# Shared experts: four activation buffers, the second routing between the steps, weights fetched to freed places

### Which function is being tuned?

```python
x = x + L0_ffn(L0_cond(x))       # pooled attention, then 14 routed (top 2) and 2 shared experts
x = x + L1_ffn(L1_cond(x))       # a matrix per batch row, then 8 routed experts (top 2)

def L0_ffn(x):                   # 32 * 128 tokens of width 128, hidden width 256
    gates = softmax(x @ router_w)
    ...                          # top 2, renormalised to masked
    routed_out = einsum('end,ne->nd', ffn(x, rms_w, w1, w2), masked)
    shared = ffn(x, rms_w_s, w1_s, w2_s).sum(0)
    return routed_out + shared   # ffn: silu(rms_norm(x) * rw @ W1) @ W2
```

### Which lines change?

1. The rounded activations and residuals of every second step (`n // 2 % 2`) go to `ys16`, a view of the idle `y_rows` ring. The rounding waits for the down matmuls two steps back, from n = 4 on.
2. Only ten of the weight splits of layer 0 stand before the first shared step on VectorE. The other six are done in pairs in steps 0 to 2. ScalarE no longer waits for all of them, but in `split_w(e)` for the one whose raw place it writes.
3. The second group's routing stands behind VectorE's step 3, its rank matmul before the down matmuls of step 4 in TensorE's order. Its gates, and ScalarE's exponentials for them, are moved behind the routed tiles of layer 0.
4. The raw weights of layer 1 go first to three places in `xT`, free once the hidden rows are split, and then to the two in `record_ring`. Their fetch waits for `s_hlo`, and from the fourth on for ten splits. The first eight routed records are fetched with fewer waits.
5. The down matmuls alternate between banks 7 and 5 instead of 6 and 7, and the second rank uses bank 4.

```diff
--- before.py
+++ after.py
@@ -134,7 +134,7 @@
 
         def raw1(e):
             k = e % RAWS1
-            return raw1w[:, k, :] if k < 2 else xT[:, (k - 2) * STG:(k - 1) * STG]
+            return xT[:, k * STG:(k + 1) * STG] if k < 3 else raw1w[:, k - 3, :]
 
         wr_late = hT[:, :, :].rearrange("p k t -> p (k t)")[:, 0:WRING // 2 * REC1].rearrange(
             "p (s c) -> p s c", s=WRING // 2)
@@ -228,8 +228,19 @@
         def bank(n):
             return ps[:, n, :]
 
-        def rank_bank(l, g):
-            return bank(7 if l or g else 4)
+        ys16 = ys[:, :, :, :].rearrange("p a h d -> p (a h d)").bitcast(F16).rearrange("p (m c) -> p m c", m=4)
+
+        def shared_hi(n):
+            return ys16[:, n % 2, :] if n // 2 % 2 else hh[:, n % 2, :]
+
+        def shared_lo(n):
+            return ys16[:, 2 + n % 2, :] if n // 2 % 2 else hlo[:, n % 2, :]
+
+        def shared_bank(k):
+            return bank(7 - 2 * (k % 2))
+
+        def rank_bank(l):
+            return bank(7 if l else 4)
 
         def bank16(n):
             return ps[:, n, :].bitcast(F16)
@@ -292,10 +303,10 @@
             sp.dma_start(rec1[1:2, :, DB_AT:DB_AT + D], dbh[:, 1, :]).then_inc(s_dbrow, 16)
 
             sp.wait_ge(s_late, 16 * 10)
-            sp.wait_ge(s_rec0, 10)
+            sp.wait_ge(s_hlo, NQ)
             for e in range(E1):
-                if e == 2:
-                    sp.wait_ge(s_hlo, NQ)
+                if e == 3:
+                    sp.wait_ge(s_rec0, 10)
                 if e >= RAWS1:
                     sp.wait_ge(s_rec1, e - RAWS1 + 1)
                 for k, w in enumerate((gw, uw)):
@@ -326,6 +337,8 @@
                                      s["w"][slot], 16)
                 sp.wait_ge(s_te[l], g + 1)
                 for j in range(WRING):
+                    if l == 0 and g == 0 and j == WRING // 2:
+                        sp.wait_ge(s_sU, ES * NQ)
                     load_record(0, j)
                 loops = (tm - WRING) // WRING
                 with sp.Fori(1, loops + 1) as turn:
@@ -334,12 +347,13 @@
                 for j in range(WRING * (loops + 1), tm):
                     load_record(0, j)
 
+            sp.wait_ge(s_rec1, RAWS1)
+            sp.wait_ge(s_rec0, E0)
+            sp.wait_ge(L[1]["st"][YRING // 2 - 1], 16)
+            for g in range(G):
+                records(0, g)
             sp.wait_ge(s_rec1, E1)
             sp.wait_ge(s_dbrow, 32)
-            sp.wait_ge(L[1]["st"][YRING // 2 - 1], 16)
-            sp.wait_ge(s_sU, ES * NQ)
-            for g in range(G):
-                records(0, g)
             for g in range(G):
                 records(1, g)
             for q in range(NQ):
@@ -507,7 +521,7 @@
 
                 pe.wait_ge(s_oh[l], g + 1)
                 e = NEXP[l]
-                o = rank_bank(l, g)
+                o = rank_bank(l)
                 pe.matmul(o[:, 0:NT * e], ustrict16[:, :], oh16[:, :, 0:e], start=True, stop=False,
                           skip_group_check=True)
                 for t in range(NT):
@@ -564,7 +578,6 @@
             pe.wait_ge(s_rec0, ES)
             for j in range(ES):
                 shared_up(0, j)
-            rank_mm(0, 1)
 
 
             def shared_down(k):
@@ -572,13 +585,13 @@
                 if k >= 2:
                     pe.wait_ge(s_sY, k - 1)
                 for t in range(QB):
-                    o = bank(6 + k % 2)[:, t * D:t * D + D]
+                    o = shared_bank(k)[:, t * D:t * D + D]
                     first = True
                     for j in range(ES):
                         for c in range(FC):
                             at = W2_AT + 2 * D * c
                             w2h, w2l = rec0[:, ER + j, at:at + D], rec0[:, ER + j, at + D:at + 2 * D]
-                            h_, l_ = (v[:, j, c * 512 + t * P:c * 512 + t * P + P] for v in (hh, hlo))
+                            h_, l_ = (v(2 * k + j)[:, c * 512 + t * P:c * 512 + t * P + P] for v in (shared_hi, shared_lo))
                             pe.matmul(o, h_, w2h, start=first, stop=False, skip_group_check=True)
                             pe.matmul(o, h_, w2l, start=False, stop=False, skip_group_check=True)
                             mm = pe.matmul(o, l_, w2h, start=False, stop=(j == ES - 1 and c == FC - 1),
@@ -586,11 +599,12 @@
                             first = False
                 mm.then_inc(s_sD, 1)
 
-            pe.wait_ge(s_idx[0], G)
             for k in range(NQ + 1):
                 if 0 < k < NQ:
                     for j in range(ES):
                         shared_up(k, j)
+                if k == 5:
+                    rank_mm(0, 1)
                 if k >= 1:
                     shared_down(k - 1)
 
@@ -678,6 +692,7 @@
                     step(i)
 
             pe.wait_ge(s_sY, NQ)
+            pe.wait_ge(s_idx[0], G)
             for g in range(G):
                 tiles(0, g)
             pe.wait_ge(s_iscat, 1)
@@ -825,7 +840,6 @@
             route_act(0, 0)
             for i in range(NQ + 2, E0):
                 split0(i)
-            route_act(0, G - 1)
 
             def shared_silu(n):
                 act.wait_ge(s_sU, n + 1)
@@ -835,12 +849,13 @@
                 nc.scalar.activation(hf[:, j, :].rearrange("p (c t) -> p c t", c=FC), ps[:, 2 * j:2 * j + 2, :],
                                      ACT.Silu, scale=INV).then_inc(s_sS, 1)
                 act.wait_ge(s_sS, n + 1)
-                if n >= 2:
-                    act.wait_ge(s_sD, n // 2)
-                nc.scalar.copy(hh[:, j, :], hf[:, j, :]).then_inc(s_sHi, 1)
+                if n >= 4:
+                    act.wait_ge(s_sD, n // 2 - 1)
+                nc.scalar.copy(shared_hi(n), hf[:, j, :]).then_inc(s_sHi, 1)
 
             def split_w(e):
 
+                act.wait_ge(s_rec0, e + 9)
                 act.wait_ge(s_raw1[e % RAWS1], 16 * 7 * (e // RAWS1 + 1))
                 r = raw1(e)
                 nc.scalar.mul(rec1[:, e, 0:4 * F].rearrange("p (m k f) -> p m k f", m=2, k=2)[:, :, 0, :],
@@ -852,7 +867,6 @@
 
             nc.scalar.preload_act_table(ACT.Silu)
             act.wait_ge(s_zfill, 16 * G)
-            act.wait_ge(s_rec0, E0)
             for k in range(NQ):
                 shared_silu(2 * k)
                 split_w(k)
@@ -954,6 +968,8 @@
 
             def front1(g):
 
+                if g == 0:
+                    route_act(0, G - 1)
                 for t in range(NT + 3):
                     n = g * NT + t
                     if t < NT:
@@ -1103,7 +1119,7 @@
 
                 lge, dde, d2e, cde = lg[:, :, 0:e], dd[:, :, 0:e], d2[:, :, 0:e], cd[:, :, 0:e]
                 iota = cst[:, C_IOTA:C_IOTA + e].unsqueeze(1).broadcast_to([P, NT, e])
-                m2, m2s, mtop, code, zs, g1, g2, den = (sm[:, i, :] for i in range(8))
+                m2, m2s, mtop, code = (sm[:, i, :] for i in range(4))
                 raw = bank(6 if l else 5 + g)[:, 0:NT * e].rearrange("p (t e) -> p t e", e=e)
                 dve.wait_ge(s_lg[l], (g + 1) * (NT if l else NQ // G))
                 link(v.tensor_reduce(mtop, raw, AX.X, ALU.max))
@@ -1128,7 +1144,7 @@
                     v.tensor_copy(m2s, m2)
                     v.tensor_copy(dds[:, :, 0:e], dde).then_inc(s_diff[l], 1)
 
-                rb = rank_bank(l, g)
+                rb = rank_bank(l)
                 dve.wait_ge(s_rank[l], g + 1)
                 link(v.tensor_scalar(nti[:, 0, 0:e], rb[:, NT * e:(NT + 1) * e], SLOTS - 1.0, None, ALU.add))
                 link(v.tensor_scalar(nti[:, 1, 0:e], nti[:, 0, 0:e], SLOTS.bit_length() - 1, None,
@@ -1151,6 +1167,11 @@
                 link(v.tensor_scalar(tef[:, 1, 0:tm], tef[:, 0, 0:tm], e - 1.0, None, ALU.min))
                 v.tensor_copy(te[:, l, g, 0:tm], tef[:, 1, 0:tm]).then_inc(s_te[l], 1)
 
+            def gates(l, g):
+
+                e = NEXP[l]
+                gs = slice(g * NT, (g + 1) * NT)
+                zs, g1, g2, den = (sm[:, i, :] for i in range(4, 8))
                 dve.wait_ge(s_ex[l], g + 1)
                 link(v.tensor_reduce(zs, ex[:, :, 0:e], AX.X, ALU.add))
                 link(v.reciprocal(g1, zs))
@@ -1217,21 +1238,21 @@
                     copy_hT(q - 1)
             copy_hT(NQ - 1)
             route(0, 0)
-            for i in range(2, E0):
+            gates(0, 0)
+            for i in range(2, 10):
                 split0(i)
-            route(0, 1)
 
 
             def shared_split(n):
                 j = n % 2
                 dve.wait_ge(s_sHi, n + 1)
-                v.tensor_tensor(hlo[:, j, :], hf[:, j, :], hh[:, j, :], ALU.subtract).then_inc(s_sLo, 1)
+                v.tensor_tensor(shared_lo(n), hf[:, j, :], shared_hi(n), ALU.subtract).then_inc(s_sLo, 1)
 
             def shared_add(k):
 
                 dve.wait_ge(s_sD, k + 1)
                 xq = xs[:, QB * k:QB * k + QB, 0:D]
-                v.scalar_tensor_tensor(xq, bank(6 + k % 2).rearrange("p (t d) -> p t d", d=D), INV, xq,
```

(10 more changed lines are left out.)

### What does the profiler show before the change?

One profiled execution on the slowest core, in us unless ns is written; L12 is line 12 of the kernel. 1 busy time (PEld: TensorE's weight loads), 2 busy tenths in 40 slices (PEclk: granted clock), 3 DMA queues, 4 the chain that ended last, 5 costly groups with the idle time before them and its releaser, 6 DMA issues.

```text
span 546.9 us, 12409 instructions
## 1 busy us (share of the span) xinstructions
PE 375.2 (69%) x4023; PEld 308.7 (56%) x4023; DVE 376.3 (69%) x962; ACT 262.3 (48%) x626; POOL 271.5 (50%) x277
## 2 busy tenths in 40 slices
PE   4964650466773899989988928925999899991000
PEld 2453530254452888878876716714999799990000
DVE  4475979854535678968888678672988678888221
ACT  2467830545546456656655415413676567660000
POOL 6000007787775000047746777777771057724772
PEclk9986555589878999999995555556999999997555
DMA  9994002545212799989962128114999959934322
GB/s 211 287 404 169 1 1 78 154 145 157 80 49 71 230 317 326 330 272 358 362 213 59 55 53 301 55 53 145 307 342 322 331 176 348 369 125 129 83 80 54
DMA packets 80672, 103.93 MB, mean 190 GB/s; under 512 B 10273, under 2 KB 60529, under 8 KB 80625
## 3 DMA queue, kind: packets, MB, share of 16 engines
q1 hardware_dynamic: 42144, 58.17, 30.7%
q10 hardware_dynamic: 29968, 28.34, 16.4%
q0 software_dynamic: 8512, 16.85, 10.4%
HBM read 34.54 MB, written 32.51 MB: 123 GB/s over the span
## 4 chain that ended last, share of the span: by engine, by line
PE 37%; DVE 20%; POOL 17%; issue 11%; ACT 10%; DMA 3%; ACTq 1%; POOLq 0%; DVEq 0%; SPq 0%
POOL rows L387 11%; POOL records L400 6%; PE ps L625 4%; PE ps L626 3%; PE ps L627 3%; PE ps L641 2%; PE ps L643 2%; PE ps L642 2%; PE ps L716 2%; DVE hidden_hi L1276 2%; PE ps L582 2%; PE ps L604 2%; DVE hidden_lo L1228 2%; PE ps L584 2%; ACT hidden L875 2%
## 5 line engine op out<-in xcount | busy, mean ns | idle before, releaser
L387 POOL DMA_INDIRECT rows<-rows_hl,slot_index x128 | 135.8, 1061 | 111.0 <-DVE slot_index L1145 72.3
L400 POOL DMA_INDIRECT records<-expert_out,slot_index x96 | 93.3, 972 | 80.1 <-DMA expert_out<-y_rows 51.8
L868 ACT COPY xt<-ps 128x512 f16<-128x512 f16 x108 | 63.0, 587 | 57.1 <-PE ps L604 37.8
L400 POOL DMA_INDIRECT xT<-expert_out,slot_index x32 | 32.9, 1027 | 75.3 <-DMA expert_out<-y_rows 65.9
L604 PE MATMUL ps<-ident,row_ring 128*128 128x128 f16 x432 | 41.8, 221 | 12.4 <-issue 11.6
L625 PE MATMUL ps<-xt,record_ring 128*128 128x256 f16 x160 | 45.0, 281 | 3.5 <-ACT xt L868 2.3
L626 PE MATMUL ps<-xt,record_ring 128*128 128x256 f16 x160 | 44.8, 280 | 0.0
L627 PE MATMUL ps<-xt,record_ring 128*128 128x256 f16 x160 | 44.7, 279 | 0.0
L625 PE MATMUL ps<-xt,hT 128*128 128x256 f16 x152 | 41.5, 273 | 2.5 <-ACT xt L868 1.6
L1228 DVE TENSOR_TENSOR hidden_lo<-hidden,hidden_hi 128x1024 f16<-128x1024 f32 x16 | 19.5, 1224 | 34.2 <-ACT hidden_hi L840 34.2
L1281 DVE TENSOR_TENSOR hidden_lo<-hidden,hidden_hi 128x512 f16<-128x512 f32 x60 | 41.6, 693 | 2.1
(11 more groups left out here) (246 smaller groups left out, 1210.1 us busy)
## 6 DMA issues: line engine op xcount, KB each, us to landing
row_ring<-rows ACTq DMA_DIRECT2D x54, 256.0 KB, 3.9
expert_out<-y_rows ACTq DMA_DIRECT2D x54, 256.0 KB, 3.8
record_ring<-records SPq DMA_DIRECT2D x24, 418.0 KB, 4.2
hT<-records SPq DMA_DIRECT2D x24, 418.0 KB, 4.1
record_ring<-records SPq DMA_DIRECT2D x32, 256.0 KB
rows<-cond_w SPq DMA_DIRECT2D x2, 3840.0 KB, 17.9
hT<-records SPq DMA_DIRECT2D x28, 256.0 KB
x_rows<-in_x SPq DMA_DIRECT2D x8, 256.0 KB, 6.2
```

Of the source, the lines that this page charges most:

```text
L387: nc.gpsimd.indirect_dma_start(rows_d[g], bass.IndirectOffsetOnAxis(ap=idx[:, l, k, b:b + 1], axis=0), hl[:, b, :], None).then_inc(s_scat[ ...
L400: nc.gpsimd.indirect_dma_start(gathered(l, b)[:, k, :], None, y_d[g], bass.IndirectOffsetOnAxis(ap=idx[:, l, k, b:b + 1], axis=0)).then_in ...
L868: nc.scalar.copy(xt[:, b, :, :].rearrange("p k s -> p (k s)"), bank16(b)[:, 0:2 * SLOTS]).then_inc(s["xt"], 1)
```

### How fast was the old version?

| | before |
|---|---|
| time, median (lowest to highest) | 545.6 us (544.8 to 546.3) |
| profiled execution's own time / span | 548.76 us / 546.9 us |
| busy: TensorE, VectorE, ScalarE, GpSimd | 375.2, 376.3, 262.3, 271.5 us |
| TensorE and granted clock, 88 to 100 us | idle, 0.50 |
| TensorE and granted clock, 160 to 180 us | 11.45 of 20 us busy, 0.76 |
| first down matmul of the shared steps | 111.20, 119.85, 130.94, 139.59, ... 157.51, 168.60, 177.25 us |
| last shared result added | 182.3 us |
| one silu / one rounding of 128x1024 on ScalarE | 1.00 us / 1.04 us |
| one residual of 128x1024 on VectorE | 1.22 us |
| adding one step's result on VectorE | 0.68 us |
| `split_w` of one expert: ScalarE, VectorE | about 1.5 us, 1.7 us |
| `split0` of one expert on VectorE | 0.73 us |
| second routing with its gates, VectorE | 94.98 to 108.75 us |
| up matmul 128x512 at half and full clock, one every | 0.43 us, 0.21 us |
| scatter of rows on GpSimd, one every | about 1.3 us, 64 in layer 0, from 82.3 us |

### What was predicted before the run?

The shared stage was taken as bound by a loop of waits, not an engine. First pair at 93, steps and routing gave 150 us, half clock about 157 instead of 182.3: 25 us less, so 520.5 us, range 512 to 530.

### Faster or slower?

New time over old: 0.9418, so faster.

| | before | after |
|---|---|---|
| time, median of 4 runs (lowest to highest) | 545.2 us (542.8 to 546.3) | 514.3 us (513.7 to 514.6) |
| ratio to before, 95% interval | 1 | 0.9418 (0.939 to 0.9445) |
| span of the profiled execution | 546.9 us | 512.7 us |
| first shared residual starts | 108.79 us | 89.93 us |
| last shared result added (end of the stage) | 182.3 us | 149.1 us |

The kernel is 30.9 us faster. The spans differ by 34.2 us, as the profiled execution of the kernel before (548.76 us) was 3.6 us above its median. 33.2 us of the 34.2 are there when the shared experts end. What follows takes the same time to within 1 us. So the stage alone has to be explained.

The account below looks back on a forecast made before the run.

Parts of the forecast that it names:

- The wait that goes: Shared experts: the second buffer removes ScalarE's 3.34 us wait for down matmuls; steps of 8.65 us become 5.75, first three 6.3.
- The early start: Start of shared experts: six splits and the routing wait, so the first residual comes at 90.6 us, 18 us earlier.
- the half clock: Shared stage's start and after the routing gap: one TensorE step each about 4 us longer, moving the end to about 157.
- the 150 us for full clock: End of the shared stage: sum of first pair, steps and routing, before the half-clock steps are added.
- The three early steps: First three shared steps: 6.3 us each, as VectorE has two splits more in them.
- the step with the routing: Between shared steps three and four: 12 us of routing, summed as 2.4 + 12 + 2.4; little of it hides.
- the second group's scatters: Second group, beside the shared stage: 32 at 1.3 us from about 125, ending near 170, before they are needed.
- The gates and a table load: Behind the first routed layer: cost 3 to 4 us, but GpSimd has about 5 us of lead, so nothing.
- The rival: Whole shared stage: TensorE stays at half clock, steps take 10.5 us of matmuls, kernel about 544 us; chance of same 0.03.

### Why was the prediction right, and where its sum was off?

**The outcome.** The change made the kernel 30.9 us faster (545.2 to 514.3 us, ratio 0.9418), because ScalarE no longer waits for the down matmuls before it rounds the next activations. That is shown by one run: the kernel before with nothing but the second buffer pair took 522.0 us beside 546.6 us, 24.6 us less. The rest of the change with one buffer pair took 538.4 us, 8.2 us less. The product of their ratios, 0.9561 x 0.9867 = 0.9434, lies within the interval of the whole change (0.9418, 0.939 to 0.9445), so the two parts add. The forecast was 520.5 us with a range of 512 to 530: the direction and the range held, the size was 6 us too small.

**The wait that goes.** The prediction said that a step of 8.65 us, with 3.34 us of waiting in it, would become one of 5.5 to 6.3. It did. With the buffer pair alone a step took 5.5 us at full clock, with ScalarE and TensorE 98 and 99% busy. In the changed kernel the steps without the routing took 5.3 to 7.0 from one added result to the next. The Trainium skill, in "Perfetto Trace Analysis", section Optimization Strategy, says that the same gap repeated on an engine that should be saturated can mean too few buffers. Here it did: in the changed kernel with one buffer pair ScalarE again waited 3.34 us in every full-clock step, and with two pairs no rounding waited at all.

**A second gain of the buffer.** The kernel before had steps of 11.1 us besides those of 8.65: TensorE idled up to 2.2 us between its bursts, and its granted clock was down in some of them (0.50 from 120 to 124 us, 0.55 from 157 to 164 us). With the buffer pair alone TensorE was 96% busy from 112 to 148 us, at a clock of 1.00. Its stage lost 27.7 us: seven steps at 3.2 us less are 22, and the other 5.5 are what the seven steps before took beyond 8.65 each. The prediction had most of this in its sum, which took full clock for all steps but two because the windows of before granted more where TensorE was denser. It didn't name it as a gain of its own.

**The early start.** It was put at 18 us, and the first residual came 18.9 us earlier. It was right not to count it whole: the routing, which used to stand in front, came to lie between two steps, whose first down matmuls there are 15.5 us apart. In the kernel with one buffer pair the start was as early, yet the stage ended only 10.8 us earlier.

**What the early start rests on.** The prediction took it for granted that the weights of layer 1 would be there. They are only because the fetch goes first to places that are free at 67 us. With the old places and the old wait in the changed kernel it took 527.3 us, 12 to 13 us more. ScalarE stood for 13.9 us until the first weights landed, where the changed kernel has it stand for 5.4, and the second silu stood behind that in its program: 9 us, still there behind the routing. The other 3 us in the stage came with a half clock that lasted longer and returned at the end. So the early order without the early fetch gained nothing: the changed kernel with the old fetch (527.3 us) is slower than the kernel before with the buffers alone (522.0).

**The step that failed: the half clock.** The prediction added full-clock steps up to 150 us for the end of the stage and put "one step each at about 4 us more" on top, for half clock at the start and behind the routing, which made 157. The trace has 149.1. The 4 us stood for a whole step at half clock (10.5 us of matmuls against about 6) with TensorE as the engine waited for. The clock was 0.50 at both places (87 to 96 us, and 124 to about 130), but it came back within the step. TensorE worked at half clock from 91.74 to about 96.7 us and from 127.80 to about 130.8, 8 us together; full clock would have saved half of that, an estimate of 4 us. Of this not all reached the stage, since the matmuls ran beside ScalarE and VectorE: ScalarE waited only 1.51 us for TensorE at the first place and 1.26 at the second. When matmuls without use kept the clock at 1.00 through both gaps, these waits shrank to 0.15 us and nothing, the two steps took 1.1 and 1.0 us less and the stage 2.2 us less, and the kernel took 514.3 us, the same as without them. The term was mis-sized: about 7 us, where 2.2 were measured.

**Where two errors met.** With the clock kept at 1.00 the stage lasted 57.0 us, which from the first residual of the changed kernel (89.93) gives an end at 146.9, an estimate. So the 150 us for full clock were 3 us too long, and it is luck that they lie so near the measured 149.1, which has half clock in it. The three early steps took 17.1 us at full clock instead of 18.9, as VectorE needed 5.9 us for one and not 6.3, and the step with the routing took 15.5 instead of 16.8. The stage ended 8 us before the forecast and the kernel's time is only 6 us below it, because the 182.3 us that it started from were read in an execution slower than the median.

**What lay behind the stage.** The prediction had the second group's scatters end near 170 us; some took up to 3 us instead of 1.3, and they ended at 177.8. Nothing waited for them: the routed layer ran 33.0 us earlier up to its gathers, as the stage did. The gates and a table load, moved behind the routed tiles, were put at nothing. They delay VectorE there by 4.3 us: its first sum comes at 258.12 us, where the earlier end of the stage alone would put it at 253.8. GpSimd's timeline after shows that hardly anything of it reaches the next scatters:

```profile
256.88 0.94 POOL L414 DMA_INDIRECT records<-expert_out,slot_index  x1 [9.77 <-DMA expert_out<-y_rows]
...
297.26 0.99 POOL L401 DMA_INDIRECT rows<-rows_hl,slot_index  x1 [0.58 <-issue]
```

The gathers start 33.0 us earlier than before (289.85) and the scatters 32.8 us earlier (330.07). So the delay costs at most about 0.2 us there, since GpSimd is still at its gathers.

**The rival.** The prediction's way to no gain, half clock through the whole stage for 544 us, didn't come: the clock was 0.64 in 88 to 100 us and 1.00 in the 24 us after it.

### What carries over to other kernels?

A wait of the same length that comes back in every step, on an engine whose work doesn't depend on what it waits for, marks a buffer that is too few; look for an idle ring to lend one. An earlier start has to be checked against everything the first step needs: here 23.5 us of earlier fetch decided whether the new order paid. And a price for half clock is not one step at double length: it counts only the matmuls that run before the clock comes back (8 us of them here, an estimate of 4 us more), and of these only what another engine waits for (2.2 us).

### What did the runs show of the hardware?

In the changed kernel the granted clock fell in TensorE's two long gaps and came back while it worked. Fine windows of both places: us, then busy time and count of PE, PEld, DVE, ACT, POOL; granted clock, DMA share, GB/s. TensorE's last matmuls before the first gap end at 84.3 us and work resumes at 91.74; behind the routing it resumes at 127.80.

```profile
85.00:86.00 1.00, 0.00 (x0) 0.00 (x0) 1.00 (x4) 0.00 (x0) 0.69 (x2) 1.00 0.22 63
86.00:87.00 1.00, 0.00 (x0) 0.00 (x0) 1.00 (x4) 0.00 (x0) 1.00 (x1) 0.73 0.42 131
87.00:88.00 1.00, 0.00 (x0) 0.00 (x0) 1.00 (x4) 0.00 (x0) 0.70 (x2) 0.50 0.19 66
...
95.00:96.00 1.00, 1.00 (x13) 1.00 (x11) 1.00 (x3) 1.00 (x3) 0.85 (x1) 0.50 0.39 127
96.00:97.00 1.00, 1.00 (x15) 1.00 (x14) 1.00 (x4) 1.00 (x2) 0.69 (x2) 0.65 0.32 87
...
130.00:131.00 1.00, 1.00 (x14) 1.00 (x12) 1.00 (x1) 1.00 (x2) 1.00 (x1) 0.59 0.00 0
```

The clock went from 1.00 to 0.50 (2.4 to 1.2 GHz) while the engine idled, and back while it was busy without a break. The Trainium skill says the same in "TensorE: Matmul & The Clock Gate", section What's actually happening: the throttled state is the default, and activity releases it. Here the trace agrees. In the same page's section HAM oscillation it advises, for matmuls with few rows, to restructure the loop so that TensorE stays warm. Here keeping it warm brought nothing that could be measured in the kernel's time (514.3 us either way), since ScalarE waited for TensorE only 1.51 us at the first stretch and 1.26 us at the second. I had not expected a stretch at half clock, with TensorE 100% busy in it, to cost the step so little.

Short gaps alike did not have the same outcome. Before the last down matmuls TensorE waited 2.49 us both in the changed kernel and in the one with the old fetch; the clock was 1.00 behind that gap in the first (145 to 149 us) and 0.50 in the second (156 to 159 us), where the stage took 1.6 us longer from there to its end. Why it differed stays open.
